# Another interleaving of the work streams in the text encoder of a fused embedding kernel

**Profiler page.** How to read it: one execution, slowest core, us unless ns; L and a number is a source line. 1 busy time by engine, 2 the same in 40 slices (tenths; PEclk the granted TensorE clock), 3 DMA queues, 4 the chain that set the end, 5 groups by cost and what they waited for, 6 DMA issues and landing times. The chain is left out here.

```text
span 3937.1 us, 56569 instructions
## 1 busy us (share of the span) xinstructions
PE 3649.6 (93%) x21744; PEld 2446.6 (62%) x21744; DVE 2384.3 (61%) x4486; ACT 2131.3 (54%) x3282; POOL 1114.7 (28%) x1035
## 2 busy tenths in 40 slices
PE   4899999999999999999985999999999999949998
PEld 3355555555555555555553676766767667628998
DVE  6576666766667666667634446566565655634443
ACT  0555556555565555655542667575665756614333
POOL 5233324333243332433322001211112022033444
PEclk7899999999999999999997999999999999979999
DMA  7333333333333333333254111111111111116663
GB/s 179 110 119 94 103 112 112 118 96 102 113 113 116 98 100 114 115 115 98 88 161 139 34 25 38 34 31 39 36 35 33 34 43 33 28 43 183 170 173 95
DMA packets 238732, 356.66 MB, mean 91 GB/s; under 512 B 43280, under 2 KB 137264, under 8 KB 234272
## 3 DMA queue, kind: packets, MB, share of 16 engines
q1 hardware_dynamic: 214464, 288.91, 25.2%
q0 software_dynamic: 23232, 63.36, 6.0%
q10 hardware_dynamic: 768, 0.79, 0.1%
HBM read 230.37 MB, written 107.36 MB: 86 GB/s over the span
## 5 line engine op out<-in xcount | busy, mean ns | idle before, releaser
L640 DVE TENSOR_REDUCE mx<-ring 128x2 f32<-128x1024 f32 x768 | 928.2, 1224 | 392.1 <-PE ring L405 386.3
L533 ACT ACTIVATE probs<-ring 128x1024 f32<-128x1024 f32 x768 | 774.7, 1025 | 584.8 <-PE ring L418 578.9
L1695 DVE TENSOR_REDUCE a_nmx<-a_ring 128x1 f32<-128x561 f32 (+1 forms) x480 | 343.6, 736 | 196.2 <-PE a_ring L1360 101.1
L1417 ACT ACTIVATE a_ring<-a_ring,a_nmx 128x561 f32<-128x561 f32 (+1 forms) x480 | 333.9, 696 | 219.9 <-DVE a_nmx L1695 218.3
L1264 POOL TENSOR_SCALAR_AFFINE_SELECT a_probs<-a_probs 128x256 f32<-128x256 f32 (+1 forms) x240 | 93.8, 391 | 1105.4 <-ACT a_probs L1453 1105.3
L1453 ACT ACTIVATE a_probs<-a_ring 128x561 f32<-128x561 f32 (+1 forms) x480 | 286.7, 637 | 170.6 <-PE a_ring L1360 168.8
L405 PE MATMUL ring<-k_stack,q_stack 48*128 48x512 f32 x1536 | 347.7, 469 | 29.9 <-DVE mx L640 11.6
L432 PE MATMUL acc<-probs,vals 128*32 128x512 f32 x3072 | 373.7, 604 | 0.0
L418 PE MATMUL ring<-q_stack,k_stack 64*128 64x512 f32 x1536 | 346.8, 470 | 22.9 <-DVE y L628 5.2
L1360 PE MATMUL a_ring<-a_k_hh,a_q_hl 128*128 128x256 f32 (+1 forms) x960 | 311.4, 339 | 23.1 <-DVE a_q_hl L1675 11.3
L1360 PE MATMUL a_ring<-a_q_hl,a_k_hh 128*128 128x256 f32 (+1 forms) x960 | 289.5, 326 | 18.6 <-ACT a_ring L1417 12.7
(11 more groups left out here) (231 smaller groups left out, 6940.1 us busy)
## 6 DMA issues: line engine op xcount, KB each, us to landing
q_stack<-qk_scratch SPq DMA_DIRECT2D x576, 64.0 KB, 2.3
k_stack<-qk_scratch SPq DMA_DIRECT2D x576, 64.0 KB, 2.4
qk_scratch<-qk_hi SPq DMA_DIRECT2D x32, 768.0 KB, 3.6
qk_scratch<-qk_lo SPq DMA_DIRECT2D x32, 768.0 KB, 5.2
a_q_hm<-a_q_hl SPq DMA_DIRECT2D x48, 280.5 KB
a_k_hh<-a_k_hh SPq DMA_DIRECT2D x48, 280.5 KB
tokens<-h_out SPq DMA_DIRECT2D x33, 384.0 KB, 3.0
h_in<-tokens SPq DMA_DIRECT2D x32, 384.0 KB, 4.2
```

The lines of the kernel that those rows point to most:

```text
L533: nc.scalar.activation(probs[n % 2][:, pair:pair + 2, x // 2, :], buf[:, :, :], ACT.Exp, scale=DK ** -0.5).then_inc(act, 1)
L640: nc.vector.tensor_reduce(mx[s][:, i, :].rearrange("p (r t) -> p r t", r=2)[:, :, t], buf[:, :, :], AX, ALU.max).then_inc(dve, 1)
L1417: nc.scalar.activation(buf, buf, ACT.Exp, bias=nmx[0:r, i, h:h + 1], accum_out=sums[0:r, i, h:h + 1]).then_inc(act, 1)
L1695: nc.vector.tensor_reduce(nmx[0:r, i, h:h + 1], flat(buf)[0:r, 0:N], AX, ALU.max, negate=True).then_inc(dve, 1)
```

**Old kernel.**

- time, median of 3 runs: 3942.7 us (3939.03 to 3948.08)
- the profiled execution: 3939.03 us, span 3937.1 us
- TensorE busy: 3649.6 us (93%)
- VectorE busy: 2384.3 us (61%)
- ScalarE busy: 2131.3 us (54%)
- GpSimd busy: 1114.7 us (28%)

**Reference program.**

```python
# B = 8 samples, S = 512 tokens, D = 192, H = 12 heads, dk = 16, 4 layers
def layer(h, p):
    q = heads(h @ wq + bq_)
    k = heads(h @ wk + bk_)
    v = heads(h @ wv + bv_)
    scores = jnp.einsum('bhqd,bhkd->bhqk', q, k) / jnp.sqrt(jnp.float32(dk))
    attn = jax.nn.softmax(scores, axis=-1)
    o = jnp.einsum('bhqk,bhkd->bhqd', attn, v)
    o = o.transpose(0, 2, 1, 3).reshape(B, S, D)
    h = _ln(h + o @ wo + bo_, g1_, bn1_)
    ff = jax.nn.relu(h @ w1 + b1_) @ w2 + b2_
    h = _ln(h + ff, g2_, bn2_)
    return (h, None)
```

**Modification.** The string ORDER is replaced by another arrangement of the same letters: the count of each letter is the same, and every function is as it was. The half-turn now begins tx, exp, exp, nt0, and ends maxt, f2, v0, v1, ln2, ev2; qk1 and qk2 stand among the f1 steps, later than before. No instruction of a full half-turn is added or left out, but the order in which each engine meets them is another, and with it the rotation of the three buffers.

```diff
-ORDER = "hjmemehememehmepmehemheejeepphmejempemjefeepemfmefmfepmfmfmefmmpmmfmmfemfemffjmpjp"
+ORDER = "jeehemehememhmepemhemheepheejmeppmememefmepmmfefmjmpjemmfmffefmepemfemfmmpmfmfjjfp"
```

**Estimate beforehand.** TensorE was taken to set the pace, with waits for three PSUM buffers. The terms summed to +4.3 us, less some 1 for slack: +3 us a half-turn, about +90 us, giving 4032 us, 8 in 10 within 3970 to 4080.

**Outcome.** Run time went up by 3.1%.

The changed kernel takes 4063.1 us (4056.4 to 4069.4) against 3940.9 us for the kernel before in the same series: the ratio is 1.031, with a 95% interval of 1.029 to 1.033. It is slower by 122 us. The profiled execution has a span of 4066.6 us against 3937.1, and all of that difference lies in the encoder: its last relu starts at 2223.5 us of the span against 2093.5.

What follows compares the result with a forecast made beforehand.

Steps and rivals of the forecast that it cites:

- 58 us of work and 3 of waits: Encoder half-turn before the change: about 58 us of TensorE work, the other 3 us waits for one of three PSUM buffers.
- The head: Half-turn's start up to pv0: same work, but seven exps instead of six follow the tx copy on ScalarE; +0.9 us.
- The wait of the first query-and-key product (qk0) for the residual add: Before qk0: the old 0.39 us wait for the encoder's residual add goes; -0.4 us a half-turn.
- The middle: Between pv2 and f1: VectorE about 11 us against 10 of TensorE work; +1.3 us before pv3, +1.3 before first f1.
- The stretch where qk1 and qk2 now stand: Among the f1 steps: the low parts of qk1 and qk2 and four reductions queue up; +1.2 us a half-turn.
- filling: Between pv2 and f1: qk1 and qk2 no longer stand there to give the buffers' readers time; +1.3 us at two places.
- 11 us of VectorE work with 10 of TensorE work: Between pv2 and f1: seven reductions, qk0's low part and the ft subtraction, about 11 us, against 10 us on TensorE.
- The discount of 1 us for slack: Whole half-turn: some 1 us taken off the +4.3 us sum for slack that a walk misses.

**Why the prediction was right.**

The prediction gave 4032 us within 3970 to 4080, and slower with 0.85; the kernel took 4063 us. It walked the new order by hand against the three PSUM buffers, with the durations of the readers, and named three places of new waits and one wait that would go. Below, a quiet half-turn is one without a fall of TensorE's clock.

- **The main cause is TensorE's waits for the three buffers of the ring.** A step waits until the step three openings back has been read. In the changed order that reading is too often longer than the TensorE work in between. Quiet half-turns last 64.95 us against 61.36, 3.59 us more, about 111 us over 31. The prediction took a half-turn before as 58 us of work and 3 of waits; the starts of TensorE's steps give 58.2 and 3.1 before, and 58.0 and 6.9 after. That the loss hangs on how long buffers are held was shown by halving the row maxima (a reduction takes 1.22 us, halved 0.69; the other half of the keys left out), with the order of all steps untouched: the quiet half-turns of the two orders then differ by 2.46 us instead of 3.59, and the kernels by 78.5 us instead of 122. That the 2.46 us which stay are waits too, mostly for exps, copies and low parts, is read from the timelines alone.
- **The head, up to the first product of probabilities and values (pv0), was predicted at +0.9 us and measured +0.64.** Its first part on TensorE is paced by ScalarE, which has the tx copy and seven exps there instead of six. With the changed head alone in the old order the kernel took 3974 us, 37 above the kernel before in that series; a little under half of that came behind the head, where one max step had to be placed. So the head accounts for the smaller part: 0.64 us x 31 are 20 us.
- **The wait of the first query-and-key product (qk0) for the residual add was predicted to go, -0.4 us.** It did go.
- **The middle, from pv2 to the first f1, was predicted at +2.6 us, 1.3 before pv3 and 1.3 before the first f1, and measured +2.4.** It is the largest term. Three waits for reductions stand there in the timeline: 0.85 and 0.39 us before pv3, and 0.76 before the first f1. With only the max steps between pv2 and pv4 moved, the quiet half-turn fell by 1.3 us and the kernel took 4042 us.
- **The stretch where qk1 and qk2 now stand, from the first f1 to the third, was predicted at +1.2 us and measured +1.0.** The predicted cause was low parts and reductions queueing on VectorE (a low part is what the copy of a product in a shorter format leaves of it). That was only half of it: the stretch took 8.78 us with whole and with halved reductions. What sets it is the round trip of qk2's own buffer: the end on TensorE, the copy on ScalarE of 0.69 us, the low part on VectorE of 0.75, while only two short steps of 0.33 us stand before the step that needs that buffer.
- **The reason given for the middle, that qk1 and qk2 are missing there as filling, did not hold as it was put.** With the two products put back to the middle of the changed order the kernel took 4127 us, 64 more than without: 0.9 us more in a quiet half-turn, 28 us in all, and the rest in more falls of the clock. There qk brings its own round trip, and each half-turn waited 0.9 us for it, and 0.7 us for a relu that the late qk had covered. In the old order the same products do serve as filling: put late there, alone, they cost 51 us (3988 us). The step max20 then waited 0.9 us for the reduction of max13, and the transpose ft 0.7 us for an exp. The comparison of 11 us of VectorE work with 10 of TensorE work in the stretch gave the size about right, but a sum over a stretch is not the mechanism.
- **The discount of 1 us for slack was too large.** The terms added up to +4.3 us and the half-turn grew by 3.59, so the discount had to be 0.7; and 4.3 less 1 was then rounded down from 3.3 to 3. The forecast of +3 us gave 90 us instead of 111.
- **The clock was not in the prediction at all.** TensorE's granted clock, 1.00 from 200 to 1900 us before, fell to 0.50 (1.2 GHz) for some microseconds in eight of 28 half-turns, and six of these lasted 68.0 to 68.2 us instead of 64.95. This is about 20 us of the 129.5 between the two spans. The stated range held them by luck, as nothing in the prediction made room for them. The Trainium skill, "TensorE: Matmul & The Clock Gate", Part 1, gives the engine a lower state of 1.2 GHz and an upper one of 2.4 GHz, with the lower as the default and activity as what releases the engine from it. The traces agree on the levels: 0.50 and 1.00 in stretches that lie wholly within one. They agree on the activity only in part. The order before, with whole or halved maxima, with the new head alone or with qk1 and qk2 late alone, never fell from 200 to 1900 us, and neither did the changed order with halved maxima. But the order with only max steps moved fell more often than the changed one, although its half-turns hold fewer waits.

Together: 0.64 + 2.4 + 1.0 - 0.4 = 3.6 us by stretch against 3.59 measured, and 111 + 20 = 131 us, as an estimate, against 129.5 in the spans. What decides whether a given half-turn has a fall of the clock is open. All eight half-turns with falls have one right behind the waits of 0.85 and 0.39 us in the middle, from ft to pv3. With the max steps moved each fall lies at that same place, behind waits of 0.65 and 0.41 us. With halved maxima, where these waits are 0.32 and 0.32 us, there is none; but there is none either in the old order with qk1 and qk2 late, whose middle has waits of 0.9 and 0.7 us. Six of the eight also have one in the head, and the same head in the old order kept the clock at 1.00.

**What to carry to other kernels.**

With a small ring of output buffers in fixed rotation, walk the order step by step. For each opening, compare the read chain of the step that held the buffer last (all its readers in series, and what queues ahead of them on their engines) with the TensorE work that stands between. A sum of busy times over the stretch, or "more long products here", does not tell it: here moving two products away from the middle cost 51 us in one order, and moving the same two back to the middle cost 64 us in another, 28 of them in waits. Take the holder of a buffer from the rotation in the kernel: where a reduction and an exp ended within 0.03 us of each other, the profile named the wrong one. When TensorE paces a kernel and its share of busy time falls by a few per cent (here from 98 to 94% of the encoder, 300 to 1800 us), look at the granted clock of each stretch before all the loss is given to the waits.

**What the runs showed of the hardware.**

In a timeline at full clock TensorE did a score step of two matmuls in row groups of 48 or 64 in 0.33 us. During a fall of the clock in the changed kernel the eight transposes of ot took 1.94 us instead of 1.08. Steps that wait for a reader anyway lose less: exp10, max01, exp11 and max02 start at 952.93, 953.52, 953.99 and 954.85 and ot at 955.57, 2.64 us in all, and the same four steps in a quiet half-turn took 2.10 (1020.53 to 1022.63). So a fall costs less than the TensorE work in it would suggest: a half-turn with two falls, together some 10 us at the lower clock (the granted share was 0.66 over 950 to 960 us and 0.83 over 970 to 980), lasted 3.1 us longer.
